# ScalarE evicts all twelve kept sums before it does the border; the front's dummy matmuls move 512 columns each

## The chip, the cores and the metric

The program runs on the eight cores of one Trainium2 chip, one image of the batch on each core, the same program everywhere and no traffic between cores. The metric is the device time in microseconds of the slowest core. The kernel before takes 101.98 us, the median of 3 runs (101.89 to 102.16).

## The reference

For each image of 64 x 64 pixels with 16 channels (float32), two blocks run in a row.

The first one computes an angle for each pixel and averages nine bilinear samples along it, and nine at right angles to it:

```python
h = relu(conv3x3(x, w3, b3)); theta = pi * sigmoid(conv1x1(h, w1, b1))
acc = 0
for t in range(-4, 5):                       # _oriented_pool(x, vx, vy)
    acc = acc + bilinear_sample(x, yy + t * vy, xx + t * vx)
tan_feat, nor_feat = pool(x, cos, sin), pool(x, -sin, cos)
r = relu(conv1x1(concat(tan_feat, nor_feat), wr, br)); w = sigmoid(conv1x1(r, we, be))
x = (w[:16] + w[16:]) * x
```

The second one is a layer norm, a 1x1 convolution, a 2D Fourier transform, a mix of channels with a GELU, the inverse transform, a residual, a second layer norm, a depthwise 3x3 convolution with a GELU and a last residual. The change touches only the first block.

## The kernel before

The work is written by hand for each engine, with semaphores. It falls into these stages.

**The front.** TensorE first multiplies zeros by zeros: `keep_clock(n, unused)` issues n matmuls of the tile `clock_zeros` (128 x 128) with itself as moving operand, 128 columns each, into a PSUM bank that nobody reads. They keep TensorE at work while it would wait. `keep_clock(KEEP_START)` issues 8 of them while the image windows `win` and the weights `front_w` are loaded. Then come the 3x3 convolution (12 matmuls, `conv_ps`), the first projections (`projected(0, PROJ_FIRST)`), the angle (`z_ps`, from `hid`, which ScalarE makes), `KEEP_PROJ` = 3 dummies, projections, 3 dummies, projections (`proj_ps`), and `KEEP_TURN` = 3 dummies. VectorE turns the angle into a sine and a cosine (`turn`) meanwhile. A last dummy (`KEEP_NEAR`) stands ahead of the next stage. In a trace, one float32 matmul is two MATMUL records.

**The turned sums.** `TILES` lists 19 pairs of distances (s = 0 to 18). For each, `from_tangent(s)` and `from_normal(s)` add shifted rows of the neighbour sums `near_sum` and `near_diff` (made by GpSimd for the distances 2, 3 and 4) into the bank `TURNED_BANKS[s]`; they issue four matmuls of 512 columns on quarters of the array, eight records for one s. The first KEPT = 12 sums are copied out by ScalarE (`keep(s)`, L531, tile `kept`), so that their bank can be used again; the last seven are read from PSUM by VectorE. Ahead of `from_tangent(s)` TensorE waits until ScalarE has evicted the sum that last used the bank, 3 or 4 places before.

**The products.** VectorE multiplies each turned sum by its weights (L779, tile `prod`) in the order of `PRODUCTS`, and TensorE adds the products up (`folded`, bank `acc`).

**The border.** Pixels near the edges are corrected apart. GpSimd makes `side_t`; ScalarE makes from it nine slices of `side_h` by `side_far` (Abs, L574, 128 x 96 each) and then a Relu over them all (L594, 128 x 864), which releases `side_h_made`; GpSimd needs that at L488 (`side_w`) and ends with `ends` (L505), which releases `side_done`. TensorE waits for `side_done` late in the fold, ahead of the matmuls with `ends`. Before the change ScalarE does the nine slices in threes between keep(4), keep(5), keep(6) and keep(7), and the Relu between keep(7) and keep(8):

```python
            act.wait_ge(S("side_t_made"), 1)
            side_far(-4, -1)
            keep(5)
            side_far(-1, 2)
            keep(6)
```

**The rest** (gate, norms, Fourier transforms, convolution) follows the fold and is not touched.

Of the kernel before, what the change touches and what calls it, by code (L numbers as in the profile page):

```python
# [15 lines left out]
P = 128  # L16
CH = C // 2
LENGTH = 9
T = LENGTH // 2
# [9 lines left out]
BANK = 512  # L29
# [19 lines left out]
TURNED_BANKS = [7, 4, 5, 6, 0, 7, 5, 6, 0, 7, 5, 6, 7, 5, 6, 1, 2, 7, 5]  # L49
KEPT = 12  # L50

PRODUCTS = [0, 1, 12, 2, 3, 13, 4, 14, 5, 15, 6, 16, 7, 17, 8, 18, 9, 10, 11]
PROJ_FIRST = 2


PIECES = [(6, 0, 8, 0), (7, 0, 4, 1), (4, 4, 4, 1)]
KEEP_Z = 5
KEEP_START, KEEP_PROJ, KEEP_TURN, KEEP_NEAR, KEEP_PART, KEEP_NORM = 8, 3, 3, 1, (2, 1), ((8, 6, 8), (4, 2, 6))

CHANNEL_OF = [CH * h + 2 * q + c for q in range(4) for h in range(2) for c in range(2)]  # L60

# [188 lines left out]
def oriented_mixer(nc, win_in, img_in, zeros_in, edges_in, front_in, place_in, turn_in, late_in, masks_in, spec_in, out,  # L250
                   front_at, place_at, turn_at, late_at, masks_at, spec_at):
    with ExitStack() as ctx:
        def sb(name, *shape):
            return ctx.enter_context(nc.sbuf_tensor(name, list(shape), F32))
# [3 lines left out]
        def S(name):  # L258
            if name not in sems:
                sems[name] = ctx.enter_context(nc.semaphore(name))  # L260
            return sems[name]
# [5 lines left out]
        def K(name):  # L267
            for at, tile in ((front_at, front_sb), (place_at, place_sb), (turn_at, turn_sb), (late_at, late_sb), (masks_at, masks_sb), (spec_at, spec_sb)):
                if name in at:
                    r, c, n = at[name]  # L270
                    return tile[0:r, c:c + n]
            raise KeyError(name)
# [54 lines left out]
        touch, clock_zeros = sb("touch", P, 1), sb("clock_zeros", P, P)  # L327

        bank = [ctx.enter_context(nc.psum_tensor(f"bank{i}", [P, BANK], F32)) for i in range(8)]
# [200 lines left out]
        def _(act):  # L530
# [23 lines left out]
            def minus(j):  # L554
                return place_sb[:, place_at["minus"][1] + j + T:place_at["minus"][1] + j + T + 1]
# [4 lines left out]
            def far(n):  # L560

                act.activation(far_ps[n], tab[:, :, n - 1:, :], ACT.Abs, bias=minus(n)).then_inc(S("far_made"), 1)

            def keep(s):

                act.wait_ge(S("turned_ps"), s + 1)
                copy(kept[:, s, :], turned_ps[s][:, :]).then_inc(S("kept_sb"), 1)
# [3 lines left out]
            def side_far(j0, j1):  # L571

                for j in range(j0, j1):
                    ins = act.activation(side_h[:, T + j, :], along, ACT.Abs, bias=minus(j))  # L574
                ins.then_inc(S("side_far"), 1)
# [4 lines left out]
            act.wait_ge(S("hats_made"), 1)  # L580
            far(3)
            far(4)
            for s in range(1, 5):
                keep(s)
            act.wait_ge(S("side_t_made"), 1)
            side_far(-4, -1)
            keep(5)
            side_far(-1, 2)
            keep(6)
            side_far(2, 5)  # L590
            keep(7)
            act.wait_ge(S("side_far"), 3)
            flat = side_h[:, :, :].rearrange("p j n -> p (j n)")
            act.activation(flat, flat, ACT.Relu, bias=1.0, scale=-1.0).then_inc(S("side_h_made"), 1)  # L594
            for s in range(8, KEPT):
                keep(s)

            act.wait_ge(S("late_loaded"), 32)
            act.wait_ge(S("setup_ps"), 1)
# [55 lines left out]
        def _(v):  # L655
# [110 lines left out]
            v.wait_ge(S("near_w_made"), 3)  # L766
            for s in PRODUCTS:
                a, b = TILES[s]
# [92 lines left out]
        def _(pe):  # L861
            mm = lambda o, l, rhs, start=True, stop=True: pe.matmul(o, l, rhs, start=start, stop=stop, skip_group_check=True)  # L862

            def keep_clock(n, unused=bank[1]):

                for _ in range(n):
                    mm(unused[:, 0:P], clock_zeros[:, :], clock_zeros[:, :])

            lower, upper = slice(0, 64), slice(64, P)

            pe.wait_ge(S("zeros_made"), 1)
            keep_clock(KEEP_START)

            pe.wait_ge(S("front_loaded"), 16)
            pe.wait_ge(S("win_loaded"), 32)
# [8 lines left out]
            def projected(w0, w1):  # L884

                for w in range(w0, w1):
                    for d in range(2):
                        ins = mm(proj_ps[64 * d:64 * d + 64, 32 * w:32 * w + 32], win[:, w, 1:H + 1], proj[:, d, :])
                return ins
# [6 lines left out]
                    ins = mm(dst, hid[:, j, :], K("w1"))  # L896
            ins.then_inc(S("z_ps"), 1)

            keep_clock(KEEP_PROJ, bank[7])
            projected(PROJ_FIRST, NW // 2)  # L900
            keep_clock(KEEP_PROJ, bank[7])
            projected(NW // 2, NW).then_inc(S("proj_ps"), 1)

            fold = K("fold")
            keep_clock(KEEP_TURN, bank[7])
            pe.wait_ge(S("place_loaded"), 16)
            pe.wait_ge(S("turn_made"), 1)
            for i in range(2):
# [30 lines left out]
            def folded(n):  # L939

                nonlocal folds
                ins = None
                for _ in range(n):
                    s = 0 if folds == 0 else 1 + PRODUCTS[folds - 1]
                    rows = slice(64 * (folds % 2), 64 * (folds % 2) + 64)
                    pe.wait_ge(S("prod_made"), folds + 1)
                    ins = mm(acc[rows, :], fold, prod[:, s, :], folds < 2, False)
                    folds += 1
                return ins
# [4 lines left out]
            for s, (a, b) in enumerate(TILES):  # L954
# [7 lines left out]
                elif before:  # L962
                    pe.wait_ge(S("prod_made"), 2 + PRODUCTS.index(before[-1]))
                elif turned_ps[s] is bank[5]:
# [13 lines left out]
            folded(10)  # L978
            pe.wait_ge(S("prod_made"), 2 + PRODUCTS.index(16))
            pe.wait_ge(S("late_loaded"), 32)  # L980
# [176 lines left out]
```

## Time and profile before

| | us |
|---|---|
| median of 3 runs (range) | 101.98 (101.89 to 102.16) |
| the profiled execution's own time | 101.77 |
| its span, slowest core (core 1) | 100.0 |
| spans of the other seven cores | 93.1 to 93.9 |
| PE busy (share of the span) | 91.6 (92%) |
| DVE, ACT, POOL busy | 45.2, 35.8, 32.2 |
| dummies (`bank<-clock_zeros`), PE busy | 21.1, 120 records |
| chain that ended last: PE, ACT, DVE, DMA | 74%, 9%, 7%, 4% |

PE is TensorE, ACT is ScalarE, DVE is VectorE, POOL is GpSimd. The span runs from the first to the last instruction of a core; the execution's own time is 1.77 us longer than the span of its slowest core. All matmuls stand under one line (L862), so they are told apart by their tiles.

### The profile page before, as it was taken

What the parts mean: (1) busy time and instruction counts of PE and PEld (TensorE: products, weight loads), DVE (VectorE), ACT (ScalarE), POOL (GpSimd) and SP (SyncE); (2) the same over time, 40 slices, a digit from 0 to 9 for tenths busy, and PEclk for the clock granted to TensorE, in tenths of its full rate; (3) what the DMA queues carried; (4) which work ended last, traced back from release to release, by engine and by line L of the source; (5) the groups of instructions that cost most, each with busy time, mean ns of one, the idle gap of its engine ahead of it and who ended that gap; (6) DMA issues with size and microseconds to landing.
All of it is one profiled execution on the core that took longest, in us unless ns stands there. A gap on an engine that the chain in (4) does not pass through costs nothing.

```text
span 100.0 us, 2141 instructions; the slowest of 8 cores (93.1 to 100.0 us)
## 1 busy us (share of the span) xinstructions
PE 91.6 (92%) x896; PEld 60.4 (60%) x896; DVE 45.2 (45%) x114; ACT 35.8 (36%) x77; POOL 32.2 (32%) x58
## 2 busy tenths in 40 slices
PE   5999999999999799999999978996999999899960
PEld 5847989634541354224366677896289989775420
DVE  0000842950998079993000176735209276650210
ACT  5002004407699600002102482635663262642130
POOL 7300002987995999984700022000000000000000
PEclk9999999999999999999999999999999999999997
DMA  1979820013000000000000000000000000000022
GB/s 29 256 179 252 238 92 0 5 24 64 0 7 3 0 0 0 0 7 0 7 0 0 0 0 0 0 7 0 0 7 0 0 7 0 0 7 0 0 52 52
DMA packets 2286, 3.23 MB, mean 32 GB/s; under 512 B 1040, under 2 KB 1424, under 8 KB 2276
## 3 DMA queue, kind: packets, MB, share of 16 engines
q1 hardware_dynamic: 2132, 3.00, 11.9%
q8 instruction: 7, 0.11, 0.5%
q10 hardware_dynamic: 144, 0.09, 0.3%
q14 instruction: 3, 0.02, 0.1%
HBM read 2.81 MB, written 0.28 MB: 31 GB/s over the span
## 4 chain that ended last, share of the span: by engine, by line
PE 74%; ACT 9%; DVE 7%; DMA 4%; issue 2%; SPq 0%; ACTq 0%
PE bank L862 74%; DMA win<-in_win 4%; ACT kept L531 3%; ACT side_h L574 2%; ACT side_h L594 1%; DVE st L812 1%; DVE x L793 1%; DVE st L796 1%; PE bank L1053 1%; DVE kept L822 1%; ACT prod L531 1%; ACT prod L615 1%; ACT st L626 1%; ACT hid L539 0%; DVE st L820 0%
## 5 line engine op out<-in xcount | busy, mean ns | idle before, releaser
L862 PE MATMUL bank<-clock_zeros 128*128 128x128 f32 x120 | 21.1, 331 | 1.0 <-DVE clock_zeros L664 1.0
L862 PEld LDWEIGHTS bank<-clock_zeros 128*128 128x128 f32 x120 | 18.1, 232 | 2.6 <-issue 1.2
L862 PE MATMUL bank<-near_sum,turn_c 64*64 64x512 f32 x60 | 19.2, 619 | 0.2 <-ACT kept L531 0.2
L862 PE MATMUL bank<-near_diff,turn_c 64*64 64x512 f32 x60 | 19.2, 621 | 0.0
L862 PEld LDWEIGHTS bank<-near_sum,turn_c 64*64 64x64 f32 x60 | 6.5, 139 | 9.1 <-issue 7.6
L862 PE MATMUL bank<-near_sum,place_c 64*64 64x512 f32 x16 | 10.4, 769 | 0.7 <-ACT kept L531 0.7
L862 PE MATMUL bank<-projp,turn_c 64*64 64x512 f32 x16 | 10.4, 771 | 0.0
L862 PE MATMUL bank<-prod,place_c 128*64 128x512 f32 x40 | 9.5, 602 | 0.0
L531 ACT ACTIVATE kept<-bank 128x512 f32<-128x512 f32 x12 | 6.9, 593 | 5.2 <-PE bank L862 5.1
L443 POOL TENSOR_TENSOR near_sum<-projp 128x512 f32<-128x512 f32 x3 | 3.8, 1272 | 13.6 <-ACT projp L531 13.6
L779 DVE TENSOR_TENSOR prod<-kept,bank 128x512 f32<-128x512 f32 x12 | 7.8, 677 | 0.0
L862 PE MATMUL bank<-spec_c,prod 128*64 128x64 f32 (+1 forms) x224 | 7.1, 221 | 0.2 <-DVE prod L371 0.2
L531 ACT ACTIVATE prod<-bank 128x256 f32<-128x256 f32 (+1 forms) x10 | 4.3, 429 | 7.8 <-PE bank L862 6.9
L862 PEld LDWEIGHTS bank<-spec_c,prod 128*64 128x64 f32 (+1 forms) x224 | 6.6, 129 | 0.4 <-ACT prod L531 0.3
L862 PEld LDWEIGHTS bank<-near_diff,turn_c 64*64 64x64 f32 x60 | 6.4, 139 | 0.0
L862 PE MATMUL bank<-zT,cw 112*128 112x256 f32 (+1 forms) x18 | 5.7, 459 | 0.1
L862 PEld LDWEIGHTS bank<-prod,place_c 128*64 128x64 f32 x40 | 2.5, 136 | 5.2 <-issue 4.5
L862 PEld LDWEIGHTS bank<-zT,cw 112*128 112x128 f32 x18 | 3.2, 189 | 2.6 <-issue 2.4
L382 DVE COPY prod<-bank 64x256 f32<-64x256 f32 x6 | 2.5, 421 | 4.3 <-PE bank L862 4.2
L784 DVE TENSOR_SCALAR rT<-bank,late_w 128x128 f32<-128x128 f32 x1 | 0.3, 350 | 9.1 <-PE bank L862 9.1
L600 ACT ACTIVATE hb<-bank,late_w 32x128 f32<-32x128 f32 x1 | 0.4, 358 | 11.4 <-PE bank L862 11.4
L862 PEld LDWEIGHTS bank<-front_w,win 96*64 96x64 f32 x64 | 3.7, 223 | 1.3 <-issue 1.3
(168 smaller groups left out, 145.6 us busy)
## 6 DMA issues: line engine op xcount, KB each, us to landing
late_w<-in_late SPq DMA_DIRECT2D x1, 968.0 KB, 6.8
spec_c<-in_spec SPq DMA_DIRECT2D x1, 416.0 KB, 9.1
win<-in_win SPq DMA_DIRECT2D x2, 198.0 KB, 3.6
turn_c<-in_turn SPq DMA_DIRECT2D x1, 256.0 KB, 4.9
img<-in_img SPq DMA_DIRECT2D x1, 256.0 KB, 8.5
out<-prod SPq DMA_DIRECT2D x2, 128.0 KB, 2.3
border<-border_scratch SPq DMA_DIRECT2D x2, 72.0 KB, 2.6
front_w<-in_front ACTq DMA_DIRECT2D x1, 89.0 KB, 3.6
```

The lines of the kernel that those rows point to most:

```text
L382: return copy(dst, Z_ps[q][64 * kxh:64 * kxh + 64, :].rearrange("p (n r c i) -> p n r c i", n=8, r=2, i=2)[:, :, ri])
L443: pl.tensor_tensor(near_sum[:, n - 1, :], shifted(n), shifted(-n), ALU.add).then_inc(S("far_added"), 1)
L531: copy = lambda dst, src, **kw: act.activation(dst, src, ACT.Copy, **kw)
L574: ins = act.activation(side_h[:, T + j, :], along, ACT.Abs, bias=minus(j))
L594: act.activation(flat, flat, ACT.Relu, bias=1.0, scale=-1.0).then_inc(S("side_h_made"), 1)
L615: act.activation(tg[:, 32 * h:32 * h + 32, :, :].rearrange("p x s c -> p (x s c)"), gate_ps[h][:, :], ACT.Tanh, scale=0.5).then_inc(S("tg_ ...
L626: act.activation(st[:, 4, :], st[:, 3, :], ACT.Abs_reciprocal_sqrt).then_inc(S(f"ln{i}_root"), 1)
L779: v.tensor_tensor(pixels(prod[:, 1 + s, :]), pixels(turned), by_channel(weight), ALU.mult).then_inc(S("prod_made"), 1)
L793: v.scalar_tensor_tensor(out=x2[:, half, :], in0=sq[:, half, :], scalar=0.5, in1=img[:, half, :], op0=ALU.mult, op1=ALU.mult).then_inc(S(" ...
L796: ins = v.tensor_reduce(st[:, 0, half], x2[:, half, :], AX_X, ALU.add)
L812: v.tensor_reduce(st[:, 2, half], sq[:, half, :], AX_X, ALU.add).then_inc(S(f"ln{i}_square_sum"), 1)
L862: mm = lambda o, l, rhs, start=True, stop=True: pe.matmul(o, l, rhs, start=start, stop=stop, skip_group_check=True)
```

## The change

Three parts. ScalarE evicts the sums 1 to 11 one after the other, and only then makes the nine slices and the Relu of the border. VectorE's order of products has the kept sum 2 ahead of sum 12. A second kind of dummy, `keep_clock_wide`, moves 512 columns (the zeros, read four times over): 2 of them and one of 128 columns take the place of the 8 at the start, and one takes the place of the 3 in each of the three later places. The one dummy of `KEEP_NEAR` stays as it is, and so do all dummies behind the front.

```diff
-PRODUCTS = [0, 1, 12, 2, 3, 13, 4, 14, 5, 15, 6, 16, 7, 17, 8, 18, 9, 10, 11]
+PRODUCTS = [0, 1, 2, 12, 3, 13, 4, 14, 5, 15, 6, 16, 7, 17, 8, 18, 9, 10, 11]
...
-KEEP_START, KEEP_PROJ, KEEP_TURN, KEEP_NEAR, KEEP_PART, KEEP_NORM = 8, 3, 3, 1, (2, 1), ((8, 6, 8), (4, 2, 6))
+KEEP_START, KEEP_PROJ, KEEP_TURN, KEEP_NEAR, KEEP_PART, KEEP_NORM = 1, 1, 1, 1, (2, 1), ((8, 6, 8), (4, 2, 6))
...
-            for s in range(1, 5):
+            for s in range(1, KEPT):
                 keep(s)
             act.wait_ge(S("side_t_made"), 1)
-            side_far(-4, -1)
-            keep(5)
-            side_far(-1, 2)
-            keep(6)
-            side_far(2, 5)
-            keep(7)
-            act.wait_ge(S("side_far"), 3)
+            side_far(-T, T + 1)
+            act.wait_ge(S("side_far"), 1)
             flat = side_h[:, :, :].rearrange("p j n -> p (j n)")
             act.activation(flat, flat, ACT.Relu, bias=1.0, scale=-1.0).then_inc(S("side_h_made"), 1)
-            for s in range(8, KEPT):
-                keep(s)
...
+            def keep_clock_wide(n, unused):
+
+                wide = clock_zeros[:, :].unsqueeze(1).to_broadcast([P, BANK // P, P])
+                for _ in range(n):
+                    mm(unused[:, :].rearrange("p (a b) -> p a b", a=BANK // P), clock_zeros[:, :], wide)
+
             pe.wait_ge(S("zeros_made"), 1)
-            keep_clock(KEEP_START)
+            keep_clock_wide(2 * KEEP_START, bank[1])
+            keep_clock(1)
...
-            keep_clock(KEEP_PROJ, bank[7])
+            keep_clock_wide(KEEP_PROJ, bank[7])
             projected(PROJ_FIRST, NW // 2)
-            keep_clock(KEEP_PROJ, bank[7])
+            keep_clock_wide(KEEP_PROJ, bank[7])
             projected(NW // 2, NW).then_inc(S("proj_ps"), 1)
...
-            keep_clock(KEEP_TURN, bank[7])
+            keep_clock_wide(KEEP_TURN, bank[7])
```

ScalarE's order in the stage of the turned sums, with the semaphores waited for; `kept` is an eviction, `side_h` the border. Before:

```order
L531 ACTIVATE kept<-bank 128x512 [waits turned_ps] x4
L574 ACTIVATE side_h<-side_t,place_c 128x96 [waits side_t_made]
L574 ACTIVATE side_h<-side_t,place_c 128x96 x2
L531 ACTIVATE kept<-bank 128x512 [waits turned_ps]
L574 ACTIVATE side_h<-side_t,place_c 128x96 x3
L531 ACTIVATE kept<-bank 128x512 [waits turned_ps]
L574 ACTIVATE side_h<-side_t,place_c 128x96 x3
L531 ACTIVATE kept<-bank 128x512 [waits turned_ps]
L594 ACTIVATE side_h<-side_h 128x864 [waits side_far]
L531 ACTIVATE kept<-bank 128x512 [waits turned_ps] x4
L600 ACTIVATE hb<-bank,late_w 32x128 [waits setup_ps,late_loaded]
```

And in the changed kernel, from the same eviction on:

```order
L531 ACTIVATE kept<-bank 128x512 [waits turned_ps] x11
L574 ACTIVATE side_h<-side_t,place_c 128x96 [waits side_t_made]
L574 ACTIVATE side_h<-side_t,place_c 128x96 x8
L589 ACTIVATE side_h<-side_h 128x864 [waits side_far]
L593 ACTIVATE hb<-bank,late_w 32x128 [waits setup_ps,late_loaded]
```

All ten border operations now stand behind the eleventh of these evictions.

TensorE's order in the front; `clock_zeros` rows are the dummies. Before:

```order
L862 MATMUL bank<-clock_zeros 128x128 [waits zeros_made]
L862 MATMUL bank<-clock_zeros 128x128 x7
L862 MATMUL bank<-win,front_w 32x256 [waits win_loaded,front_loaded]
...
L862 MATMUL bank<-clock_zeros 128x128 x3
L862 MATMUL bank<-front_w,win 64x32 x12
```

And in the changed kernel:

```order
L855 MATMUL bank<-clock_zeros 128x512 [waits zeros_made]
L855 MATMUL bank<-clock_zeros 128x512
L855 MATMUL bank<-clock_zeros 128x128
L855 MATMUL bank<-win,front_w 32x256 [waits win_loaded,front_loaded]
...
L855 MATMUL bank<-clock_zeros 128x512
L855 MATMUL bank<-front_w,win 64x32 x12
```

No real matmul has moved; only the dummies between them differ.

## Rows read from the trace of the kernel before

**Rows 1.** The spans of the cores; the last column is the mean granted clock.

```profile
core 0: 93.2 us, clock 1.000
core 1: 100.0 us, clock 0.995
core 2: 93.9 us, clock 0.992
```

**Rows 2.** Timeline, PE, core 1, front: start us, us, engine, line, operation, idle before.

```profile
1.04 3.78 PE L862 MATMUL bank<-clock_zeros 128*128 128x128 f32 x16 [1.04 <-DVE clock_zeros L664]
5.18 2.79 PE L862 MATMUL bank<-win,front_w 96*32 96x256 f32 x24 [0.35 <-DMA win<-in_win]
...
9.59 1.65 PE L862 MATMUL bank<-clock_zeros 128*128 128x128 f32 x6
11.17 1.50 PE L862 MATMUL bank<-front_w,win 96*64 96x32 f32 x24
...
18.86 1.11 PE L862 MATMUL bank<-near_sum,place_c 64*64 64x512 f32 x1
```

**Rows 3.** Timeline, PE, core 0, the same places.

```profile
4.82 1.88 PE L862 MATMUL bank<-win,front_w 96*32 96x256 f32 x24
...
7.93 0.94 PE L862 MATMUL bank<-clock_zeros 128*128 128x128 f32 x6
...
13.18 0.62 PE L862 MATMUL bank<-near_sum,place_c 64*64 64x512 f32 x1
```

**Rows 4.** Timeline, PE, core 2: the convolution.

```profile
4.80 2.59 PE L862 MATMUL bank<-win,front_w 96*32 96x256 f32 x24
```

**Rows 5.** Timeline, PE, core 5: the convolution.

```profile
5.53 1.52 PE L862 MATMUL bank<-win,front_w 96*32 96x256 f32 x24 [0.71 <-DMA win<-in_win]
```

**Rows 6.** Timeline, all engines, core 1: turned sums until the records halve.

```profile
21.48 1.06 PE L862 MATMUL bank<-near_sum,turn_c 64*64 64x512 f32 x1
...
23.92 0.59 PE L862 MATMUL bank<-near_sum,turn_c 64*64 64x512 f32 x1
```

**Rows 7.** Timeline, ACT, core 1, evictions 3, 4, the first Abs, the Relu, eviction 11.

```profile
26.14 0.60 ACT L531 ACTIVATE kept<-bank 128x512 f32<-128x512 f32 x1 [0.26 <-PE bank L862]
26.99 0.60 ACT L531 ACTIVATE kept<-bank 128x512 f32<-128x512 f32 x1 [0.26 <-PE bank L862]
27.49 0.89 ACT L574 ACTIVATE side_h<-side_t,place_c 128x96 f32<-128x96 f32 x3
...
31.31 0.92 ACT L594 ACTIVATE side_h<-side_h 128x864 f32<-128x864 f32 x1
...
34.52 0.60 ACT L531 ACTIVATE kept<-bank 128x512 f32<-128x512 f32 x1 [0.83 <-PE bank L862]
```

**Rows 8.** Timeline, ACT, core 0, evictions 4 and 11.

```profile
19.32 0.60 ACT L531 ACTIVATE kept<-bank 128x512 f32<-128x512 f32 x1 [0.26 <-PE bank L862]
...
27.70 0.60 ACT L531 ACTIVATE kept<-bank 128x512 f32<-128x512 f32 x1 [0.83 <-PE bank L862]
```

**Rows 9.** Timeline, POOL, core 1: first and last use of the border's slices.

```profile
32.37 2.02 POOL L488 TENSOR_TENSOR side_w<-side_h,side_e 128x864 f32<-128x864 f32 x1 [0.90 <-ACT side_h L594]
...
43.79 0.62 POOL L505 TENSOR_TENSOR ends<-side_r 64x40 f32<-64x40 f32 x2
```

**Rows 10.** Timeline, POOL, core 0, the same two.

```profile
27.11 2.02 POOL L488 TENSOR_TENSOR side_w<-side_h,side_e 128x864 f32<-128x864 f32 x1
...
38.56 0.62 POOL L505 TENSOR_TENSOR ends<-side_r 64x40 f32<-64x40 f32 x2
```

**Rows 11.** Timeline, PE, core 1: the matmuls that wait for the border.

```profile
51.32 1.09 PE L862 MATMUL bank<-place_c,ends 128*64 128x64 f32 x16
```

**Rows 12.** Timeline, PE, core 0: the same matmuls.

```profile
44.49 1.09 PE L862 MATMUL bank<-place_c,ends 128*64 128x64 f32 x16
```

**Rows 13.** The chain that ended last, core 1: start us, us, what.

```profile
33.34 24.09 PE bank L862 x166
```

**Rows 14.** Timeline, DVE, core 0: the product of sum 12.

```profile
28.78 0.69 DVE L779 TENSOR_TENSOR prod<-bank,axis_w 128x512 f32<-128x512 f32 x1 [4.00 <-PE bank L862]
```

## The prediction

> **What bounds the kernel now.** I read the cores first, because the metric is the slowest of eight: core 1 took 100.0 us, the others 93.1 to 93.9 [rows 1]. So one core sets the time, by 6 us. Then I read TensorE's timeline of core 1 beside core 0. The same records take about twice as long on core 1 from the convolution on: six dummy records 1.65 us against 0.94, a 512-column record 1.11 against 0.62 [rows 2, 3]. The column of the granted clock hardly shows it (0.995 on core 1, [rows 1]), so here the level is read from the durations: core 1 works at 1.2 GHz, core 0 at 2.4. Core 1 gets to 2.4 GHz only among the turned sums, where a record falls from 1.06 us to 0.59, by 23.92 at the latest [rows 6]. By then it is late: its turned sums begin at 18.86, those of core 0 at 13.18 [rows 2, 3]. From the fold on both do the same work in the same time: the matmuls with the border's ends stand at 51.32 and 44.49, 6.83 apart [rows 11, 12], and the spans differ by 6.8 [rows 1]. The whole surplus is the slow front.
>
> On the fast cores, and on core 1 after its rise, the bound of the turned sums is ScalarE. Evictions 3 and 4 follow each other in 0.86 us, TensorE's own pace (two 512-column records at 2.4 GHz after each other on each quarter of the array); then three Abs of 0.89 us together lie between two evictions, and again, and a Relu of 0.92 behind them [rows 7]. TensorE waits for the banks. Behind that stage the chain is TensorE for 24.09 us without a break [rows 13], so what the turned sums give back reaches the end.
>
> **Part 1: evictions first.** On core 0 eviction 4 starts at 19.32 and eviction 11 at 27.70, 8.38 us for seven [rows 8]. At TensorE's pace seven take 7 x 0.86 = 6.02. Gain 2.36 us. On core 1 they take 34.52 - 26.99 = 7.53 [rows 7]: gain 1.51; it is less because the slow core's ScalarE did not have to wait for GpSimd's `side_t`. An eviction itself takes 0.60, so ScalarE keeps up with 0.86. A bank used again after three places leaves only about 0.1 to 0.2 us of room; if that is used up each time, some 0.3 us of the gain is lost. GpSimd's neighbour sums of distance 4 are needed from sum 12 on, later than all twelve evicted ones; they are made ahead of GpSimd's part of the border, which starts by 27.11 [rows 10] with a run of small steps before it: covered.
>
> **What is late in exchange: the border.** On core 0 eviction 11 would start at 25.34. The nine Abs follow 0.5 later, at some 0.27 each (0.89 for three with the last one's end, [rows 7]): 2.4 us; then the Relu, 0.92. GpSimd's L488 starts at about 29.3 instead of 27.11 [rows 10]. Everything up to `ends` follows it without another wait, so `ends` is done at 38.56 + 0.62 + 2.2 = 41.4. TensorE wants it at 44.49 - 2.36 = 42.13 [rows 12]: 0.7 us to spare. On core 1: eviction 11 at 33.0, L488 at 37.0 instead of 32.37, `ends` done at 43.79 + 0.62 + 4.6 = 49.0 [rows 9], wanted at 51.32 - 1.51 = 49.8 [rows 11]: 0.8 to spare. I cost the border at nothing; the cover is the fold. If it is 1 us slower than worked out, 0.3 us of the gain goes. What GpSimd does behind the border (`cw`, `mixw`) is small and not needed until the transforms.
>
> **Part 2: the products.** VectorE does sums 0 and 1 and then idles 4.00 us on core 0 for sum 12 [rows 14]. Product 2 (0.6 us) now lies in that gap. The fold is bound by TensorE, so this is worth 0; without it the earlier sums 12 to 18 would be met as well. No loss: TensorE waits for product 12 only when it writes sum 17.
>
> **Part 3: the dummies, as work.** No wide dummy is in the trace. The nearest is the 512-column record: at 2.4 GHz two follow each other in the 0.86 us of an eviction's turn [rows 7], 0.43 each, and at 1.2 GHz twice that. One wide dummy is two records: 0.86 or 1.71 us. Three narrow ones take 11.17 - 9.59 = 1.58 at 1.2 GHz [rows 2], and 0.94 with the last one's end of about 0.1 at 2.4 [rows 3]. So in each later place: +0.13 at 1.2 GHz, 0 at 2.4. At the start: 4 x 0.86 + 2 x 0.24 = 3.9 us against 3.78. On a core that waits for `win` (0.35 us on core 1) that is hidden, on core 0 it costs 0.1. Bounds: from 0, if a wide one overlaps its neighbours better, to 0.3 us at 2.4 GHz (0.1 exposed in each of three places) and 0.6 at 1.2.
>
> **Part 4: the dummies, as what goes ahead of the rise.** This is the large term, and the trace bounds it from both sides: nothing, or all of the front, 100.0 - 93.9 = 6.1 us down to the slowest of the others [rows 1]. What the rows show: all cores start with the same dummies at 1.2 GHz. On core 0 the convolution starts right behind them and takes 1.88 us, partly at the higher level; on core 2 it takes 2.59, so that core rises only near its end; core 5 waits 0.71 us for `win` and has risen before it goes on (1.52) [rows 3, 4, 5]. Core 1 waited 0.35 and did not rise (2.79) [rows 2]. So the rise is a matter of a narrow miss, differently on each core, and 8 cores make a miss likely: four executions, from 101.77 to 102.16, all look as if they had one. The new burst is denser: 512 columns in 1.71 us where four narrow dummies take 1.9, and in the later places 512 columns in 1.71 where 384 took 1.58. It also reaches 0.1 us nearer to the convolution. I take it that this turns the misses of the start into rises in most executions, because the miss was narrow and seven of eight made it with less. Against: cores that wait 0.7 us for `win` still have a hole there, and one miss of eight is enough.
>
> **The sum**, against the profiled execution's own 101.77 (0.21 below the median): -6.1 for the slow front, -2.36 for the evictions, +0.1 for the dummies = **93.4 us**.
>
> **The rivals.**
>
> *One core still misses (30%).* The dummies rise no better than before. Then 101.77 - 1.51 + 0.13 x 3 = 100.6 us. For it: the length of the burst is the same, `win` still comes late on some cores [rows 2, 5]. Where the rise falls among the turned sums moves this by about 1 us either way.
>
> The Trainium skill speaks for this rival (TensorE: Matmul & The Clock Gate, Part 1: The HAM clock gate): the warm-up is a budget of time, "not a number of matmuls". By that rule a burst as long as before does nothing new for the clock, and the time would be this rival's 100.6. The trace fits it no worse: 3.78 us of dummies were enough on seven cores and not on one.
>
> *A rise in the middle of the front (8%).* The denser later places lift the core that missed at 10 to 17 us. It then loses only part of the 5.7 us of the front: 95 to 98 us.
>
> *Slower: the rise comes later still (4%).* Each us of turned sums at 1.2 GHz costs half a us. On core 1 the rise came about 4.5 us into them. From 100.6 the kernel is slower than before as soon as the rise comes 2.9 us later, so behind about 27 us; at 28.5 it would be 103. Nothing in the rows asks for it, but the same dummies decide.
>
> *No difference (3%).* A core misses, and the border eats the 1.5 us: `ends` would have to come 2.3 us later than worked out.
>
> **How the numbers follow.** Forecast 55%, with its own range 92.7 to 94.9: below, the fast cores' 93.2 in place of 93.9; above, the lost 0.3 of the banks, the border late by 1, the dummies' 0.3, a core that waits longer for `win`. With the first two rivals the range is 92.7 to 101.0; that leaves out the last two cases and the tails. A measurement of this kernel tells a change of 0.3% (0.3 us). Faster: 0.55 + 0.30 + 0.08 and a little = 0.94; same 0.02; slower 0.04.
>
> **What would show it.** Right: eight spans within 1.5 us of each other, each near 91.5; the convolution at 1.5 to 2.6 us on all; six-record dummies replaced by two records in 0.86 us; evictions 1 to 11 at 0.86 each; the border's matmuls without a wait. The forecast is wrong if a core still shows 1.71 us for a wide dummy and a span some 7 us above the others; part 1 is wrong if evictions 5 to 11 are more than 0.9 apart, or if TensorE waits for `ends`.

## The result: 94.16 us, 0.919 of the time before

The changed kernel takes 94.16 us, the median of four runs; the kernel before 102.07. The ratio is 0.919, with a 95% interval from 0.911 to 0.926. One of the four (103.27 us) was disturbed: the cores of one die showed a granted clock down to 0.85, two of them with spans of 100.9 and 101.5 us, and the comparison and all counts below leave it out, so that it stays open whether these two also missed the rise; the other three lie between 93.86 and 94.21. The forecast was 93.4, in a range from 92.7 to 101.0. The profiled execution took 94.21 us, with a span of 92.4. Its cores (span, granted clock):

```profile
core 0: 91.4 us, clock 0.996
...
core 3: 92.2 us, clock 1.000
...
core 6: 92.4 us, clock 1.000
```

All eight lie between 91.4 and 92.4; no core stands apart by 6 us any more [rows 1]. TensorE's timeline of the front on core 0 of the changed kernel, with the columns of rows 2:

```profile
1.04 4.21 PE L855 MATMUL bank<-clock_zeros 128*128 128x512 f32 x6 [1.04 <-DVE clock_zeros L657]
5.17 1.57 PE L855 MATMUL bank<-win,front_w 96*32 96x256 f32 x24
...
7.99 1.12 PE L855 MATMUL bank<-clock_zeros 128*128 128x512 f32 x2
9.04 0.89 PE L855 MATMUL bank<-front_w,win 96*64 96x32 f32 x24
...
13.78 0.64 PE L855 MATMUL bank<-near_sum,place_c 64*64 64x512 f32 x1
```

The core is at 2.4 GHz from about 5.2 us on. But the dummies cost more than worked out. The burst at the start lasts 4.21 us, not 3.78, so the convolution begins at 5.17 and not at 4.82 [rows 3]; it then takes 1.57 us in place of 1.88, so that what follows it begins only 0.04 us later than before (6.67 against 6.63). A wide dummy holds TensorE for 9.04 - 7.99 = 1.05 us, where three narrow ones held it for 0.87 (on core 0 of the kernel before the same projections began at 8.80, behind dummies that began at 7.93). The turned sums begin 0.6 us later than on core 0 before, 0.54 of it from the three wide dummies.

ScalarE on core 0: evictions 4, 5, 10 and 11, and the border behind them:

```profile
19.75 0.60 ACT L531 ACTIVATE kept<-bank 128x512 f32<-128x512 f32 x1 [0.26 <-PE bank L855]
20.61 0.60 ACT L531 ACTIVATE kept<-bank 128x512 f32<-128x512 f32 x1 [0.26 <-PE bank L855]
...
24.90 0.60 ACT L531 ACTIVATE kept<-bank 128x512 f32<-128x512 f32 x1 [0.26 <-PE bank L855]
25.96 0.60 ACT L531 ACTIVATE kept<-bank 128x512 f32<-128x512 f32 x1 [0.46 <-PE bank L855]
26.45 2.48 ACT L574 ACTIVATE side_h<-side_t,place_c 128x96 f32<-128x96 f32 x9
28.97 0.92 ACT L589 ACTIVATE side_h<-side_h 128x864 f32<-128x864 f32 x1
```

Evictions 4 to 11 take 6.21 us in place of 8.38 [rows 8]: 2.17 us gained. All follow each other in 0.86 but the last, 1.06. TensorE's program puts the first half of sum 12 ahead of the second half of sum 11, and sum 12 is the first whose bank was last used three places before (sum 9, whose eviction ends at 24.64); four matmul records of the two sums start together at 24.8. So the reuse after three places does cost 0.2. GpSimd's use of the border on core 0:

```profile
30.04 2.03 POOL L488 TENSOR_TENSOR side_w<-side_h,side_e 128x864 f32<-128x864 f32 x1 [2.54 <-ACT side_h L589]
...
41.47 0.62 POOL L505 TENSOR_TENSOR ends<-side_r 64x40 f32<-64x40 f32 x2
```

And TensorE's matmuls with its end:

```profile
42.76 1.09 PE L855 MATMUL bank<-place_c,ends 128*64 128x64 f32 x16
```

GpSimd now waits 2.54 us for ScalarE and ends at 42.09; TensorE comes for it at 42.76, without a wait of its own. The 0.7 us to spare are there.

### The profile page after: what moved, and what is told of

Read it like the earlier page. It is cut to its first block, busy times and chain, and to the rows that moved or that the text cites. A ratio compares the mean times of both kernels' runs of the same rounds, so it can differ in the third digit from the quotient of the medians.

```text
span 92.4 us, 2097 instructions; the slowest of 8 cores (91.4 to 92.4 us)
## 1 busy us (share of the span) xinstructions
PE 83.7 (91%) x874; PEld 52.3 (57%) x874; DVE 45.2 (49%) x114; ACT 36.6 (40%) x77; POOL 32.2 (35%) x58
## 4 chain that ended last, share of the span: by engine, by line
PE 75%; DVE 10%; DMA 5%; ACT 4%; issue 2%; SPq 0%; ACTq 0%
PE bank L855 74%; DMA win<-in_win 5%; DVE st L805 1%; DVE near_sum L684 1%; DVE x L786 1%; DVE st L789 1%; PE bank L1053 1%; DVE kept L815 1%; ACT prod L608 1%; ACT projp L531 1%; ACT prod L531 1%; DVE near_diff L692 1%; DVE tab L688 1%; ACT st L619 1%; ACT hid L539 1%
## 5 line engine op out<-in xcount | busy, mean ns | idle before, releaser
L855 PE MATMUL bank<-clock_zeros 128*128 128x128 f32 (+1 forms) x98 | 19.3, 338 | 1.0 <-DVE clock_zeros L657 1.0
L855 PE MATMUL bank<-near_sum,turn_c 64*64 64x512 f32 x60 | 17.3, 593 | 0.1
L855 PE MATMUL bank<-near_diff,turn_c 64*64 64x512 f32 x60 | 17.4, 593 | 0.0
L855 PEld LDWEIGHTS bank<-clock_zeros 128*128 128x128 f32 x98 | 13.0, 198 | 4.5 <-issue 3.2
L855 PE MATMUL bank<-projp,turn_c 64*64 64x512 f32 x16 | 8.2, 602 | 0.0
L855 PE MATMUL bank<-near_sum,place_c 64*64 64x512 f32 x16 | 8.1, 600 | 0.0
L855 PEld LDWEIGHTS bank<-late_w,prod 128*128 128x128 f32 x32 | 3.6, 192 | 0.8 <-ACT prod L630 0.8
L772 DVE TENSOR_TENSOR prod<-bank,weights 128x512 f32<-128x512 f32 x6 | 4.1, 682 | 0.0
```

What stands on the lines that cost most here:

```text
L772: v.tensor_tensor(pixels(prod[:, 1 + s, :]), pixels(turned), by_channel(weight), ALU.mult).then_inc(S("prod_made"), 1)
```

## The experiments

All start from the changed kernel. A **miss** is a core that does not come to 2.4 GHz at the start of its front and stay there; its span is 5 to 11 us above that of the fastest core (no other core is more than 2.2 above), so it can be counted in each execution. Every miss in a kept trace is a core with no rise until the turned sums. But of the 101 misses counted, 22 show a mean granted clock of 0.91 to 0.93, which by what e7 shows below is the sign of a core that rose and fell again; no trace of such a core was kept. Each kernel ran in turns with the kernel before, on three chips, and this gave what the four runs at the outset could not: of 52 further executions of the kernel before, 18 had no miss and took 94.97 to 95.75 us (95.5 in the middle), 34 had one to three and took 100.2 to 103.5, mostly 101.5 to 102.3. In all, 56 of 416 core executions missed.

**ScalarE's order alone** (e1_evict_only).

```diff
-            keep_clock_wide(2 * KEEP_START, bank[1])
-            keep_clock(1)
+            keep_clock(8)
...
-            keep_clock_wide(KEEP_PROJ, bank[7])
+            keep_clock(3, bank[7])
```

(and 3 in the other two later places.)

> ScalarE's and VectorE's new order alone, with the 8 and 3 narrow dummies of before in the front. If the change of the dummies is what lifts the slow core (my theory), one core or more still misses the rise in most executions and the time is 101.8 - 1.5 = 100.3 us (99.3 to 101.5), while cores that rise early have spans of about 91 us (93.2 - 2.2). If the new order of ScalarE were what removes the slow core, all spans would be 91 to 92 and the time 93.5.

100.65 us (99.30 to 100.91, 6 runs), 13 misses in 48. The profiled execution had three:

```profile
core 0: 91.5 us, clock 1.000
core 1: 98.9 us, clock 1.000
core 2: 90.6 us, clock 0.997
```

TensorE on its core 1:

```profile
1.04 3.78 PE L855 MATMUL bank<-clock_zeros 128*128 128x128 f32 x16 [1.04 <-DVE clock_zeros L657]
5.30 2.79 PE L855 MATMUL bank<-win,front_w 96*32 96x256 f32 x24 [0.48 <-DMA win<-in_win]
```

The same 2.79 us at 1.2 GHz as on core 1 before [rows 2]. The new order does not touch the miss; on the slowest core it is worth 1.4 us (1.51 was forecast), 102.02 - 100.65, where 102.02 is the median of the seven executions with a miss of the kernel before on the same chip.

**The dummies alone** (e2_dummies_only): the border goes back between the evictions, and `PRODUCTS` to its old order; the diff is the first two parts of the change, reversed.

> The new dummies alone, with ScalarE's border between the evictions and the old order of products. Theory: all cores rise at the start, and the time is 94.2 + 2.2 (the evictions, as measured between the evictions 4 and 11 of the changed kernel) = 96.4 us. Rival: the two parts help each other, so that a core misses here too: about 102.

96.09 us (95.85 to 96.34, 6 runs), no miss in 48. So the dummies alone remove the slow core, and they cost 0.4 us against the four executions of the kernel before without a miss on the same chip (95.46 to 95.75, 95.7 in the middle). The evictions are then worth 96.09 - 94.1 = 2.0, if the chip that the changed kernel ran on, which is not on record, is as fast. The trace gives 2.2: from the first turned sum to the matmuls with the border's ends core 0 takes 31.16 us here (13.58 to 44.74) and 28.98 in the changed kernel (13.78 to 42.76).

**Wide at the start only** (e3_wide_start).

```diff
-            keep_clock_wide(KEEP_PROJ, bank[7])
+            keep_clock(3, bank[7])
```

(in all three later places.)

> The changed kernel with the wide dummies at the start only and 3 narrow ones in each of the three later places. If the start decides the rise: all cores rise, and since a wide dummy took 1.05 us where three narrow ones took 0.87, the time falls by 0.4 to 0.55 to 93.6 us. If the denser later places are what lifts a core that missed: a core misses in most executions, 100 us or so.

93.71 us (93.50 to 93.78, 6 runs), no miss in 48. The start decides; the three wide ones in the later places cost 0.4 us (against the changed kernel's 94.12) and bring nothing.

**Nine narrow ones at the start** (e4_nine_narrow), 3 in each later place.

```diff
-            keep_clock_wide(2 * KEEP_START, bank[1])
-            keep_clock(1)
+            keep_clock(9)
```

> Nine narrow dummies at the start (about as long as the two wide and one narrow: 9 x 0.47 = 4.25 us against 4.13) and 3 in each later place, with the new order of ScalarE. If the length of the burst, which closes the hole ahead of the convolution, is what counts: no core misses and the time is 93.6 to 93.9 us. If its density counts: a core misses in many executions, about 100.3 us, fast cores near 91.4.

93.58 us (93.47 to 93.82, 6 runs), no miss in 48. One narrow dummy more than before does all that the wide ones do. Core 0 and core 3 of its profiled execution:

```profile
1.04 4.21 PE L855 MATMUL bank<-clock_zeros 128*128 128x128 f32 x18 [1.04 <-DVE clock_zeros L657]
5.17 2.34 PE L855 MATMUL bank<-win,front_w 96*32 96x256 f32 x24
```

```profile
1.04 4.21 PE L855 MATMUL bank<-clock_zeros 128*128 128x128 f32 x18 [1.04 <-DVE clock_zeros L657]
5.70 1.81 PE L855 MATMUL bank<-win,front_w 96*32 96x256 f32 x24 [0.45 <-DMA win<-in_win]
```

The burst is 4.21 us at 1.2 GHz, as long as that of the changed kernel. On core 3 TensorE then waits 0.45 us for `win`, longer than on the core that missed before [rows 2], and still rises, within the convolution (1.81 us, where it takes 2.79 at 1.2 GHz). So a wait of this length behind the burst does not by itself bring a miss. Whether waits matter at all is answered below, behind the counts.

**Wide in the later places only** (e5_wide_later).

```diff
-            keep_clock_wide(2 * KEEP_START, bank[1])
-            keep_clock(1)
+            keep_clock(8)
```

> Eight narrow dummies at the start as before, one wide in each of the three later places, new order of ScalarE. Theory now (the length of the burst at the start decides): cores miss as often as before the change (28 of 136 core executions so far with eight narrow ones), and the time of most executions is 100.6 plus 0.1 to 0.4. Rival (the denser later places lift a core that missed): missing cores rise between 10 and 17 us and have spans of 93 to 97, the time 95 to 98.

101.98 us (93.57 to 103.19, 4 runs), 5 misses in 32. The cores that missed have spans of 99.4 to 101.4, none of 93 to 97: the later places lift nobody. A miss is dearer here, as core 1 shows:

```profile
9.90 2.08 PE L855 MATMUL bank<-clock_zeros 128*128 128x512 f32 x2
11.91 1.50 PE L855 MATMUL bank<-front_w,win 96*64 96x32 f32 x24
```

At 1.2 GHz a wide dummy takes 2.01 us, three narrow ones 1.58 [rows 2]: 0.43 more, three times, is 1.3 us. Core 1 has a span of 101.4 here and of 98.9 in e1_evict_only. Of the other 1.2 us 0.2 is a later `win`; the rest lies in the turned sums, where the records of 1.06 us go on for 6.0 us here (20.45 to 26.48) and for 3.8 us there (18.98 to 22.79).

**Two wide ones and no narrow one** (e6_two_wide).

```diff
             keep_clock_wide(2 * KEEP_START, bank[1])
-            keep_clock(1)
```

> The changed kernel without the one narrow dummy behind the two wide ones. Two wide ones move 1024 columns, as eight narrow ones do, in about 3.66 us against 3.78. If the length of the burst (or its columns) decides: cores miss, as often as before or more, most executions near 100.9 us. If it is the form of a wide dummy that decides: no core misses and the time is 0.4 us below the changed kernel's, 93.7.

101.78 us (100.98 to 102.88, 4 runs), 5 misses in 32. The burst of its core 3:

```profile
1.04 3.78 PE L855 MATMUL bank<-clock_zeros 128*128 128x512 f32 x4 [1.04 <-DVE clock_zeros L657]
5.45 2.79 PE L855 MATMUL bank<-win,front_w 96*32 96x256 f32 x24 [0.64 <-DMA win<-in_win]
```

1024 columns in 3.78 us, exactly what eight narrow ones are, and as large a share of misses. So a burst of wide dummies is no denser than one of narrow ones, and these runs show no effect of the form.

**Seven narrow ones** (e11_seven_narrow): `keep_clock(7)` in place of 9.

> Seven narrow at the start, 3 in each later place. If the length of the burst decides, cores miss more often than with eight (53 of 320 core executions so far) and much more than with nine (1 of 176): 8 or more of 32 here, and the time of most executions is 100 to 101. If nine had some other merit, the share stays near that of eight, 5 of 32.

100.97 us (100.46 to 101.65, 4 runs), 20 misses in 32. With the burst's length on TensorE at 1.2 GHz, the shares are:

| burst | us | misses |
|---|---|---|
| 7 narrow (e11) | 3.36 | 20 of 32 |
| 8 narrow (before, e1, e5) | 3.78 | 74 of 496 |
| 2 wide (e6) | 3.78 | 5 of 32 |
| 9 narrow (e4, e7, e8, e9, e10, e12) | 4.21 | 2 of 320 |
| 2 wide and 1 narrow (three executions of the changed kernel, e2, e3) | 4.21 | 0 of 120 |

Seven, eight and nine narrow ones also ran in turns on one chip: 20 of 32 (e11), 14 of 88 (before), 0 of 96 (e9, e10). At 1.2 GHz the length of a burst and its number of columns go together, and no run tells them apart.

The kept traces show what the counts can't. They hold 112 cores, one execution of each of 14 kernels. Here they are by whether TensorE waited for `win` between the burst and the convolution (the waits shown are 0.16 to 1.28 us):

| burst | cores with a wait | of these missed | cores without | of these missed |
|---|---|---|---|---|
| 7 narrow | 8 | 6 | 0 | |
| 8 narrow, or 2 wide | 18 | 6 | 14 | 0 |
| 9 narrow, or 2 wide and 1 narrow | 16 | 1 | 56 | 0 |

All 13 misses stand behind a wait, of 0.21 to 0.96 us; none of the 70 cores without one missed. The one with nine narrow dummies is core 6 of e8_border_twice:

```profile
1.04 4.21 PE L858 MATMUL bank<-clock_zeros 128*128 128x128 f32 x18 [1.04 <-DVE clock_zeros L660]
5.79 2.79 PE L858 MATMUL bank<-win,front_w 96*32 96x256 f32 x24 [0.54 <-DMA win<-in_win]
```

So the longer burst does two things: fewer cores have a hole ahead of the convolution, as the burst ends when `win` has come, and of those that have one fewer miss. The length of the burst is shown to be the lever; how much of it works through the hole that it closes is not, since no run changed the hole and left the burst.

**None in the later places** (e7_none_later): nine narrow at the start, the three later calls taken out.

> Nine narrow dummies at the start and none in the three later places. Theory: the projections end 1.7 us earlier, but VectorE's chain to the sine and cosine (done at about 12.0 on core 0 before) then sets the start of the turned sums, so the gain is 0.3 to 0.5 us: 93.1 to 93.3. Rival: without them TensorE falls back to 1.2 GHz in the front on some cores, spans of 93 to 98 and the time 95 to 100.

96.54 us (96.08 to 96.74, 6 runs): 3 us slower than with them, and on all cores. The rival was right. Here the granted clock shows it, since the core had risen first. Stretches of core 7 (us, busy of PE, PEld, DVE, ACT and POOL with records, granted clock, DMA share, GB/s):

```profile
8.00:12.00 4.00, 2.29 (x73) 2.18 (x72) 2.27 (x12) 1.47 (x5) 0.62 (x1) 0.82 0.92 254
12.00:16.00 4.00, 2.94 (x14) 1.56 (x16) 3.93 (x10) 1.47 (x3) 4.00 (x4) 0.50 0.20 65
16.00:20.00 4.00, 4.00 (x22) 2.00 (x22) 2.32 (x7) 1.26 (x3) 3.21 (x11) 0.50 0.32 54
20.00:24.00 4.00, 4.00 (x38) 2.01 (x34) 3.30 (x10) 2.39 (x4) 3.92 (x7) 0.90 0.00 0
```

TensorE idles for 2.5 us (10.6 to 13.06) while VectorE works out the sine, and does the first turned sums at 1.2 GHz (0.50) until about 20.8 us. On this core the clock falls at 10.6, just as the idling begins; on core 0, with the same gap, it falls only at 13.6, behind it.

**Two instead of three in two later places** (e9_two_in_later).

```diff
-            keep_clock(3, bank[7])
+            keep_clock(2, bank[7])
             projected(PROJ_FIRST, NW // 2)
-            keep_clock(3, bank[7])
+            keep_clock(2, bank[7])
```

> Nine narrow at the start, 2, 2 and 3 in the later places instead of 3, 3 and 3. The projections end 0.58 us earlier, VectorE idles 0.38 us ahead of its first neighbour sum on core 0 of the kernel with nine narrow ones, so the gain is bounded by 0.38: 93.2 to 93.3 us against 93.6. Rival: this is too little to hold the clock, and cores show 1.2 GHz in the records, 95 or more.

93.18 us (92.98 to 93.38, 6 runs), no miss in 48 and no fall. This is the fastest version, 1% below the changed kernel (not measured on the same chip) and 0.5 us below e10_old_products, which has 3, 3 and 3 and ran on the same chip. Its core 1: the projections start 0.64 us behind the dummies, and the chain no longer goes through them but through the angle.

```profile
8.95 0.71 PE L855 MATMUL bank<-clock_zeros 128*128 128x128 f32 x4
9.59 0.89 PE L855 MATMUL bank<-front_w,win 96*64 96x32 f32 x24
```

**The border's ScalarE work doubled** (e8_border_twice), with nine narrow at the start:

```diff
             side_far(-T, T + 1)
+            for j in range(-T, T + 1):
+                act.activation(side_h2[:, T + j, :], along, ACT.Abs, bias=minus(j))
             act.wait_ge(S("side_far"), 1)
```

> Nine narrow at the start, 3 in each later place; ScalarE does nine more Abs of the border's slices into a tile that nobody reads, ahead of the Relu (2.4 us). If the border has 0.7 us to spare, as worked out: TensorE waits 2.4 - 0.7 = 1.7 us ahead of the matmuls with the border's ends and the time is 93.6 + 1.7 = 95.3. If the border has more room than that, or GpSimd catches up: less, down to 93.6.

95.42 us (94.77 to 102.41, 10 runs; one of them had a miss). That is 1.84 more than e4_nine_narrow, and 1.71 more than e10_old_products on the same chip, for 2.39 us of work. Who waited for whom on its core 0, 40 to 47 us, and the matmuls:

```profile
PEld bank L858 <- POOL ends L506: 2.3, 1, 2.3
...
PE bank L858 <- POOL ends L506: 1.5, 1, 1.5
```

```profile
44.90 1.15 PE L858 MATMUL bank<-place_c,ends 128*64 128x64 f32 x16 [1.45 <-POOL ends L506]
```

So the border is covered by 2.39 - 1.71 = 0.7 us and no more.

**The old order of the products** (e10_old_products): `PRODUCTS` of before, with nine narrow dummies and ScalarE's new order.

> Nine narrow at the start, 3 in each later place, ScalarE's new order, but VectorE's products in the order of before (sum 12 ahead of sum 2). Theory: the fold is bound by TensorE, so nothing changes: 93.6 us, within 0.2. Rival: a product that comes 0.6 us later holds up TensorE when it writes sum 17: up to 94.2.

93.71 us (93.49 to 93.85, 6 runs), against 93.58 (93.47 to 93.82) of e4 on another chip. The traces settle it: from the first turned sum to the matmuls with the border's ends core 0 takes 29.14 us in both (14.16 to 43.30, and 14.00 to 43.14).

**A wide dummy over a real row of zeros** (e12_one_row_wide).

```diff
+                pe.wait_ge(S("ends_clear"), 1)
-                wide = clock_zeros[:, :].unsqueeze(1).to_broadcast([P, BANK // P, P])
+                wide = ends[:, :, :].rearrange("p k n -> p (k n)")
...
-            keep_clock_wide(2 * KEEP_START, bank[1])
-            keep_clock(1)
+            keep_clock(9)
```

> Nine narrow at the start; in each of the three later places one dummy of 512 columns, as in the changed kernel, but its moving operand is a tile of 512 zeros (the tile of the border's ends, cleared by GpSimd) and not 128 zeros read four times. If the repeated read is what makes a wide dummy take 1.05 us instead of 0.86: a wide dummy takes 0.86 to 0.90 from start to next start and the time is 93.6 us. If any dummy of 512 columns and 128 rows of weights has it (the load of its own weights is not hidden): 1.05 us again and the time is 94.0 to 94.2.

94.13 us (93.73 to 103.49, 6 runs; one with a miss). On core 0 a wide dummy still takes 9.19 - 8.14 = 1.05:

```profile
8.14 1.12 PE L855 MATMUL bank<-ends,clock_zeros 128*128 128x512 f32 x2
9.19 0.89 PE L855 MATMUL bank<-front_w,win 96*64 96x32 f32 x24
```

It is not the repeated read. What it is follows from the records side by side, in the next section.

## Why the prediction came out as it did

**The large term was right, its reason was not.** The slow front of one core goes; 6.1 us were forecast, and 6.5 lie between executions with and without a miss. But the prediction gave the density of the new burst as the reason. It reckoned 0.24 us for a narrow record, which is 3.78 / 16 with the last record's end in it; from e11 to before to e4 each narrow dummy adds 0.42 us, 0.21 a record, so 512 columns take 1.7 us in either form (e6). The new burst is no denser. It is 0.43 us longer, 4.21 against 3.78, where the prediction had 0.1 in its sum and "the same" in its first rival, and length is what the misses follow: 20 of 32, 79 of 528, 2 of 440. That the misses went all the same was luck: the burst was longer than reckoned. What the prediction held against itself, the hole on cores that wait for `win`, was right: every traced miss has one. The Trainium skill (TensorE: Matmul & The Clock Gate, Part 1: The HAM clock gate) states the ramp as time, "not a number of matmuls". e6 agrees with it, as 4 long records and 16 short ones in the same 3.78 us missed alike, and it was the prediction that applied it wrongly, by taking the new burst for as long as the old.

**The step on chance held too much.** "A miss likely" is right (34 of 52 executions), but the four runs at hand made it look certain. The kernel before takes 95.5 us where no core misses. Of the 7.9 us that the medians differ by, 6.5 are the miss and 1.4 are there in every execution.

**The dummies as work were mis-sized**: forecast +0.1, at most 0.3. They put off the turned sums of core 0 by 0.6 us, and cost 0.4 in the time (e2). The step that failed is the price of a wide dummy in the later places, forecast at 0 more than three narrow ones and measured at 0.18. Its records do follow each other as priced, 0.85 us apart at 1.2 GHz; the weight loads of the changed kernel's first burst on core 0 show the step:

```profile
2.05 0.34 PEld L855 LDWEIGHTS bank<-clock_zeros 128*128 128x128 f32 x1 [0.52 <-issue]
2.90 0.34 PEld L855 LDWEIGHTS bank<-clock_zeros 128*128 128x128 f32 x1 [0.52 <-issue]
```

What was left out is what a group of dummies costs once, whatever its form. At 1.2 GHz three narrow ones are 3 x 0.42 = 1.27 us and took 1.58, a wide one is 1.71 and took 2.01: 0.3 more in both. At 2.4 GHz they are 0.64 and 0.86, and took 0.87 and 1.05: about 0.2 more in both. The prediction read the narrow ones with this piece and priced the wide one without it. A wide dummy costs more than three narrow ones because it moves 512 columns and they move 384. The first rival was priced too low in the same way (1.71 for 2.01): with a miss the wide dummies in the later places give 101 to 103.5 us, not 100.6 (e5, e6, e12).

**The evictions**: forecast 2.36, measured 2.17 in the trace and 2.0 in the times (e2). The 0.2 for banks used again after three places, named as a risk, is there once; it puts eviction 11 at 1.06 us behind the one before, past the 0.9 that the prediction gave as its sign of being wrong, while the other six are at 0.86.

**The border**: forecast at nothing, with 0.7 us to spare. The trace shows 0.67, and the doubled work says 0.7 (e8). **The products**: forecast 0, measured 0 (e10).

The sum with the terms as the traces have them: 101.77 - 6.1 - 2.17 + 0.6 = 94.1, against 94.21.

**Open.** What the piece of 0.2 or 0.3 us around a group of dummies is. How much of the misses is the hole and how much the burst. Why cores with the same burst rise at different times: in the kernel before, core 3 rose inside the burst (3.40 us in place of 3.78), core 2 only near the end of the convolution [rows 4].

## What to carry to other kernels

Before a change is costed on the slowest of eight cores, the span of each core over many executions should be read: a time may be a lottery of the clock, and three equal runs don't rule that out. Where TensorE must be at 2.4 GHz at a point, the share of misses is to be counted against the length of the dummy burst, one dummy at a time; here the ninth was worth 7 us (100.65 against 93.58, e1 and e4). A burst that should hand over to real work is to be measured against the arrival of that work's data, on every core. Dummies behind the rise are there to hold it: they can be thinned until the clock falls, and larger ones bring nothing. When two ways to fill a stretch are priced, both are to be read between the same two points, the start of the first record and the start of what comes next.

## What the hardware showed beyond that

The granted clock of a stretch reads 1.00 on a core that has not risen yet (core 1 before, with records twice as long), and 0.50 once it has risen and fallen again (e7). The level before a first rise can only be read from the durations.

With nothing but projections of 32 columns and a gap of 2.5 us behind them, all eight cores fell to 0.50, and the mean clocks of all six executions of e7 (0.946 to 0.964) say the same of each. The gap alone is not shown to be the cause, as core 7 fell where it began. With two or three dummies in each place (e4, e9, e10) no core did; their mean clocks are 0.991 or more.
